# Latent keys and values of a token block from one 512-column split product

### What does this kernel compute?

```python
xn = layernorm(ctx) * ln_x_g + ln_x_b          # 1024 x 256
kv = xn @ Wkv                                  # 256 x 2048: keys, then values
k, v = kv[:, :1024], kv[:, 1024:]              # 16 heads of 64 each
kn = rmsnorm(k, kn_g)                          # over the 64 of a head
sim = einsum("bhid,bhjd->bhij", qn, kn); out = softmax(sim) @ v
```

### What was edited?

A piece is now one block of 128 tokens with the 256 key and the 256 value columns of a batch side by side: one split product of 512 columns fills the bank. Pieces are both(2i), both(2i+1), turn(i-2). ScalarE takes the values half, the keys half and the squares of the keys half out of every such bank; root and scaling stay one per pair of blocks. The weights are laid out to match, and BESIDE and KEYS of the scan are set anew.

```diff
-    BESIDE = (4, 6, 7, 11, 26, 30)
-    KEYS = (5, 6, 8, 11, 14, 17, 20, 23)
+    BESIDE = (4, 5, 8, 11, 26, 30)
+    KEYS = (4, 6, 8, 10, 13, 16, 19, 25)
...
-        shape = [P, 2, 2, KD, self.COLS]
+        shape = [P, 2, KD, 2 * self.COLS]
...
         for i in range(steps + 2):
-            self.pieces += [(what, n) for what, n in (("keys", i), ("values", i - 1), ("turn", i - 2)) if 0 <= n < steps]
+            self.pieces += [("both", n) for n in (2 * i, 2 * i + 1) if i < steps]
+            self.pieces += [("turn", n) for n in (i - 2,) if n >= 0]
...
-        b, place = n // self.STEPS + 1, n % self.STEPS
-        return b if what == "keys" and place == self.STEPS - 2 and 2 <= b < self.BATCHES else None
+        b, place = n // CC + 1, n % CC
+        return b if what == "both" and place == CC - 3 and 2 <= b < self.BATCHES else None
...
-                for s in range(2):
-                    c = 2 * (n % self.STEPS) + s
-                    rows = slice(c * P, (c + 1) * P)
-                    last = split_products(nc, bank[:, s * self.COLS:(s + 1) * self.COLS], KD,
-                                          lambda k: (self.xnT[:, k, rows], self.rest_low[:, k, rows]),
-                                          lambda k: (high[:, k, :], low[:, k, :]))
+                last = split_products(nc, bank, KD, lambda k: (self.xnT[:, k, rows], self.rest_low[:, k, rows]),
+                                      lambda k: (high[:, k, :], low[:, k, :]))
...
-            elif what == "keys":
-
-                act.wait_ge(self.done, self.pieces.index(("turn", n - self.RING)) + 1 if n >= self.RING else 4)
-                nc.scalar.copy(self.keys[:, n % self.RING], src)
-
-                wait(act, self.summed, n)
-                nc.scalar.activation(self.squares, src, ACT.Square).then_inc(self.taken, 1)
...
-            elif what == "values":
-                dst = self.v[:, first:first + 2, b * self.COLS:(b + 1) * self.COLS]
-                src = src.rearrange("p (c n) -> p c n", c=2)
+            elif what == "both":
+                pair, side, cols = n // 2, n % 2, slice(n % 2 * self.COLS, (n % 2 + 1) * self.COLS)
+                b, c = n // CC, n % CC
+                nc.scalar.copy(self.v[:, c, b * self.COLS:(b + 1) * self.COLS], src[:, self.COLS:])
+                if side == 0:
+
+                    act.wait_ge(self.done, self.pieces.index(("turn", pair - self.RING)) + 1 if pair >= self.RING else 4)
+                    wait(act, self.summed, pair)
+                nc.scalar.copy(self.keys[:, pair % self.RING, cols], src[:, 0:self.COLS])
+                nc.scalar.activation(self.squares[:, cols], src[:, 0:self.COLS], ACT.Square).then_inc(self.taken, 1)
...
-            if what == "keys":
-                sizes = self.sizes[:, n % 2].rearrange("p c h -> p (c h)")
-
-                wait(dve, self.rooted, n - 1)
+            if what == "both" and n % 2 == 1:
+                pair = n // 2
+                sizes = self.sizes[:, pair % 2].rearrange("p c h -> p (c h)")
+
+                wait(dve, self.rooted, pair - 1)
                 dve.wait_ge(self.taken, i + 1)
```

More of the change, by code:

```diff
@@ L900, in load_weights @@
         if b >= 2:
-            sp.wait_ge(self.done, self.pieces.index(("values", self.STEPS * (b - 1) - 1)) + 1)
-        sp.dma_start(self.weights[:, b % 2].rearrange("p s k n -> p (s k n)"), self.env.ins["latent_weights"][b])\
+            sp.wait_ge(self.done, self.pieces.index(("both", 2 * self.STEPS * (b - 1) - 1)) + 1)
+        sp.dma_start(self.weights[:, b % 2].rearrange("p k n -> p (k n)"), self.env.ins["latent_weights"][b])\
             .then_inc(self.weights_in[b % 2], 16)
@@ L909, in scalar_weights @@
         if b >= 2:
-            act.wait_ge(self.done, self.pieces.index(("values", self.STEPS * (b - 1) - 1)) + 1)
+            act.wait_ge(self.done, self.pieces.index(("both", 2 * self.STEPS * (b - 1) - 1)) + 1)
         self.nc.scalar.copy(self.high[:, b % 2], self.weights[:, b % 2]).then_inc(self.weights_high, 1)
@@ L993, in tensor_pieces @@
             else:
-                b, side = n // self.STEPS, 0 if what == "keys" else 1
-                high, low = self.high[:, b % 2, side], self.low[:, b % 2, side]
+                b, c = n // CC, n % CC
+                high, low, rows = self.high[:, b % 2], self.low[:, b % 2], slice(c * P, (c + 1) * P)
                 pe.wait_ge(self.weights_split, b + 1)
                 pe.wait_ge(self.rows_split, 4)
-                for s in range(2):
-                    c = 2 * (n % self.STEPS) + s
-                    rows = slice(c * P, (c + 1) * P)
-                    last = split_products(nc, bank[:, s * self.COLS:(s + 1) * self.COLS], KD,
-                                          lambda k: (self.xnT[:, k, rows], self.rest_low[:, k, rows]),
-                                          lambda k: (high[:, k, :], low[:, k, :]))
+                last = split_products(nc, bank, KD, lambda k: (self.xnT[:, k, rows], self.rest_low[:, k, rows]),
+                                      lambda k: (high[:, k, :], low[:, k, :]))
             last.then_inc(self.done, 1)
@@ L1011, in scalar_pieces @@
             src = self.bank(i)
-            b, first = n // self.STEPS, n % self.STEPS * 2
             if what == "rows":
                 nc.scalar.copy(self.rows_part(self.xnT, n), src)
-                dst = self.rows_part(self.rest, n)
-            elif what == "keys":
-                act.wait_ge(self.done, self.pieces.index(("turn", n - self.RING)) + 1 if n >= self.RING else 4)
-                nc.scalar.copy(self.keys[:, n % self.RING], src)
-                wait(act, self.summed, n)
-                nc.scalar.activation(self.squares, src, ACT.Square).then_inc(self.taken, 1)
+                nc.scalar.copy(self.rows_part(self.rest, n), src).then_inc(self.taken, 1)
+            elif what == "both":
+                pair, side, cols = n // 2, n % 2, slice(n % 2 * self.COLS, (n % 2 + 1) * self.COLS)
+                b, c = n // CC, n % CC
+                nc.scalar.copy(self.v[:, c, b * self.COLS:(b + 1) * self.COLS], src[:, self.COLS:])
[4 more added lines that the diff above has]
+                nc.scalar.activation(self.squares[:, cols], src[:, 0:self.COLS], ACT.Square).then_inc(self.taken, 1)
                 if self.next_weights(what, n):
                     self.scalar_weights(act, self.next_weights(what, n))
-                continue
-            elif what == "values":
-                dst = self.v[:, first:first + 2, b * self.COLS:(b + 1) * self.COLS]
-                src = src.rearrange("p (c n) -> p c n", c=2)
-            else:
-                dst = self.kT[:, 2 * b:2 * b + 2, first * P:(first + 2) * P]
-                src = src.rearrange("p (a n) -> p a n", a=2)
-            nc.scalar.copy(dst, src).then_inc(self.taken, 1)
+            else:
+                b, first = n // self.STEPS, n % self.STEPS * 2
+                nc.scalar.copy(self.kT[:, 2 * b:2 * b + 2, first * P:(first + 2) * P], src.rearrange("p (a n) -> p a n", a=2))\
+                    .then_inc(self.taken, 1)
     def rows_part(self, turned, n):
@@ L1043, in gpsimd_pieces @@
                 nc.gpsimd.tensor_tensor(low, rows, high, ALU.subtract).then_inc(self.rows_split, 1)
-            elif what == "keys":
+            elif what == "both" and n % 2 == 1:
+                pair = n // 2
                 if self.next_weights(what, n):
                     self.low_weights(pool, nc.gpsimd, self.next_weights(what, n))
-                sizes, roots = (t[:, n % 2].rearrange("p c h -> p (c h)") for t in (self.sizes, self.roots))
+                sizes, roots = (t[:, pair % 2].rearrange("p c h -> p (c h)") for t in (self.sizes, self.roots))
                 shape = [P, 2 * self.BH]
-                pool.wait_ge(self.clamped, n + 1)
+                pool.wait_ge(self.clamped, pair + 1)
                 nc.gpsimd.tensor_tensor(roots, sizes, env.half_less[:].broadcast_to(shape), ALU.pow).then_inc(self.rooted, 1)
-                pool.wait_ge(self.rooted, n + 1)
-                keys = self.by_heads(self.keys[:, n % self.RING])
+                pool.wait_ge(self.rooted, pair + 1)
+                keys = self.by_heads(self.keys[:, pair % self.RING])
                 nc.gpsimd.tensor_tensor(keys, keys, roots.unsqueeze(2).broadcast_to([*shape, LD]), ALU.mult)\
@@ L1059, in vector_pieces @@
         for i, what, n in self.todo("vector", upto):
-            if what == "keys":
-                sizes = self.sizes[:, n % 2].rearrange("p c h -> p (c h)")
-                wait(dve, self.rooted, n - 1)
+            if what == "both" and n % 2 == 1:
+                pair = n // 2
+                sizes = self.sizes[:, pair % 2].rearrange("p c h -> p (c h)")
+                wait(dve, self.rooted, pair - 1)
                 dve.wait_ge(self.taken, i + 1)
                 nc.vector.tensor_reduce(sizes, self.by_heads(self.squares), AX.X, ALU.add).then_inc(self.summed, 1)
-                dve.wait_ge(self.summed, n + 1)
```

(5 more changed lines are left out.)

### Where does the old version spend its time?

One profiled execution on the slowest core, in us unless ns is written; L12 is line 12 of the kernel. 1 busy time (PEld: TensorE's weight loads), 2 busy tenths in 40 slices (PEclk: granted clock), 3 DMA queues, 4 the chain that ended last, 5 costly groups with the idle time before them and its releaser, 6 DMA issues. The chain is left out here.

```text
span 465.8 us, 6993 instructions; the slowest of 8 cores (458.7 to 465.8 us)
## 1 busy us (share of the span) xinstructions
PE 399.5 (86%) x2882; PEld 252.8 (54%) x2882; DVE 206.0 (44%) x412; ACT 164.2 (35%) x281; POOL 78.8 (17%) x73
## 2 busy tenths in 40 slices
PE   0968599989999888989968879979887998998996
PEld 0556485788655565846744523427534665364353
DVE  0258527994612035455506674141314543364610
ACT  0236435564722234565403521131123541233211
POOL 0005412575620108400000000000000001210000
PEclk9998759999999999999989989999899999899999
DMA  7996201011999994600009999992300003590720
GB/s 147 344 343 217 92 23 68 1 46 28 219 350 337 348 343 154 265 1 2 1 1 279 319 314 350 284 362 74 124 0 0 1 3 121 194 319 8 236 96 6
DMA packets 12192, 74.79 MB, mean 161 GB/s; under 512 B 1408, under 2 KB 1792, under 8 KB 4608
## 3 DMA queue, kind: packets, MB, share of 16 engines
q1 hardware_dynamic: 12016, 74.21, 49.2%
q10 hardware_dynamic: 144, 0.13, 0.1%
HBM read 74.27 MB, written 0.07 MB: 160 GB/s over the span
## 5 line engine op out<-in xcount | busy, mean ns | idle before, releaser
L193 POOL TENSOR_TENSOR ln_rstd<-ln_mv,half_less 64x1 f32<-64x1 f32 x15 | 8.2, 545 | 252.8 <-DVE ln_mv L186 252.8
L140 PE MATMUL psum<-lk_weights_high,lk_xnT_part 128*128 128x256 f32 x128 | 38.7, 302 | 3.0 <-ACT lat_v L1032 2.7
L141 PE MATMUL psum<-lk_weights_part,lk_xnT_part 128*128 128x256 f32 x128 | 36.5, 286 | 0.0
L142 PE MATMUL psum<-lk_weights_high,ctxT_part 128*128 128x256 f32 x128 | 36.5, 285 | 0.0
L151 PE MATMUL psum<-weight_ring,hT 128*64 128x512 f32 (+1 forms) x148 | 33.6, 579 | 1.0 <-DMA weight_ring<-in_stream 0.6
L1051 POOL TENSOR_TENSOR lk_roots<-lk_sizes,half_less 128x8 f32<-128x8 f32 x16 | 26.2, 1636 | 42.0 <-DVE lk_sizes L1067 42.0
L140 PEld LDWEIGHTS psum<-lk_weights_high,lk_xnT_part 128*128 128x128 f32 x128 | 24.8, 193 | 9.0 <-ACT lat_v L1032 4.6
L142 PEld LDWEIGHTS psum<-lk_weights_high,ctxT_part 128*128 128x128 f32 x128 | 24.9, 194 | 0.0
L141 PEld LDWEIGHTS psum<-lk_weights_part,lk_xnT_part 128*128 128x128 f32 x128 | 24.7, 193 | 0.0
L159 PE MATMUL psum<-consts 128*128 128x512 f32 x46 | 22.4, 608 | 2.0 <-PEq L2741 2.0
L151 PEld LDWEIGHTS psum<-weight_ring,hT 128*64 128x64 f32 x148 | 10.5, 136 | 17.2 <-issue 14.5
(11 more groups left out here) (455 smaller groups left out, 824.9 us busy)
## 6 DMA issues: line engine op xcount, KB each, us to landing
weight_ring<-in_stream SPq DMA_DIRECT2D x41, 1024.0 KB, 14.2
more_weights<-in_stream SPq DMA_DIRECT2D x11, 1024.0 KB, 15.1
params<-in_params SPq DMA_DIRECT2D x2, 1210.0 KB, 18.7
weight_ring<-in_stream SPq DMA_DIRECT2D x4, 512.0 KB, 12.6
lk_weights<-in_latent_weights SPq DMA_DIRECT2D x4, 512.0 KB, 13.9
moe_b<-in_b SPq DMA_DIRECT2D x2, 768.0 KB, 13.2
more_weights<-in_stream SPq DMA_DIRECT2D x2, 768.0 KB, 11.4
ctxT<-in_ctxT SPq DMA_DIRECT2D x2, 512.0 KB, 10.8
```

Source lines behind the costliest of these rows:

```text
L140: nc.tensor.matmul(out, sh, mh, start=(k == 0), stop=False)
L141: nc.tensor.matmul(out, sh, ml, start=False, stop=False)
L142: last = nc.tensor.matmul(out, sl, mh, start=False, stop=(k == chunks - 1))
```

### What were the times without the change?

| what | value |
|---|---|
| time, three runs | 470.27, 471.5, 495.71 us; median 471.5 us |
| profiled execution: its own time | 467.66 us |
| its span, slowest core | 465.8 us |
| PE busy | 399.5 us (86%) |
| PEld busy | 252.8 us (54%) |
| DVE busy | 206.0 us (44%) |
| ACT busy | 164.2 us (35%) |
| POOL busy | 78.8 us (17%) |
| split matmuls, lines 140 to 142 | 384 of 128x256; 38.7 + 36.5 + 36.5 us busy |
| copies out: lines 1019, 1022, 1032 (lat_v) | 16 each of 128x512: 585, 602, 586 ns |
| 80 to 100 us: PE, DVE, ACT busy | 18.80, 19.32, 12.79 us |

### What did the forecast say?

TensorE was taken to set the pace, nearly always busy; -1.5 us (opening), +0 to +2 (loop) and +2.2 (tail) gave about +1.5 us, so 473 us, range 467.5 to 478.

### Faster or slower?

New time over old: 1.045, so slower.

The changed kernel takes 491.8 us (median of four runs, 487.9 to 492.8) against 470.9 us of the kernel before in the same measurement: a ratio of 1.045, 95% interval 1.036 to 1.053. It is slower by 21 us. The profiled execution took 491.51 us, with a span of 489.7 us on the slowest core. Forecast were 473 us and a range from 467.5 to 478. In the profiled executions of the later runs TensorE of some cores was granted 0.81 of its clock for some 75 us late in the span, and clocks and spans of further executions, the kernel before included, fit that, so ratios leave the most disturbed ones out.

A forecast was written before the change was run, and what follows sets the result against it.

The forecast's parts named there:

- the scan's opening: Start of the scan: one product piece fewer ahead of the turn of dtx gives back 1 to 2 us.
- the sum: Whole kernel: -1.5 us at the scan's start, +0 to +2 in the steady loop, +2.2 before the scores; about +1.5 us.
- a loop: Steady run of block pairs: level or 0.1 to 0.2 us per pair slower; +0 to +2 us, partly hidden.
- the tail: Latent layer before the scores: last keys leave TensorE late, their chain delays the last turn; 2 to 2.5 us lost.
- 512 columns save little: Split matmuls: 0.213 to 0.224 us each at 512 columns, saving 0.14 to 0.27 us per block pair.
- three short evictions: ScalarE after a turn: three 256-column evictions take about 1.0 us against 0.6, so 0.3 to 0.4 us more wait per pair.

### Why was the prediction wrong?

The main cause of the slowdown is not what a piece costs but where the renumbered pieces fall: two bounds that name pieces by index let through other work than before. One, up to which GpSimd works in the scan, was set anew from 20 to 19 while the piece that it had to cover moved from 19 to 21; the other, the list of the latent layer, was left as it was. An ordinary core lost 17.4 us, 10.0 in the experts and 7.4 in the latent layer. With the split of the third weight batch moved back into the scan the experts' stretch fell from 79.6 to 74.8 us; with the latent layer's list raised from (45, 48, 50) to (46, 49, 50) its stretch fell from 27.4 to 20.1 us, where it was 20.0 before. Both together give back 12 us on such a core, and the device time was 482.4 us beside 474.9 of the kernel before on the same chip, where the changed kernel alone stands at 491.8 beside 470.9. With the scan's opening put back as well the kernel took 480.8 us beside 473.5.

- **The term that was missing from the sum, and the step that decided.** The prediction added up an opening, a loop and a tail, and looked at the bounds only where TensorE's own pieces moved. It did not ask up to which index GpSimd goes in the scan. The split of the third weight batch hangs on the piece with index 21 and the bound is 19. So the split waited for the next norm, TensorE stood 4.33 us, then ran at half clock, and the norm's own operation took 2.42 us instead of 0.40 beside GpSimd.
- **That the tail costs 2 to 2.5 us because the last keys leave TensorE late.** The place was right, the term mis-sized by a factor of three (7.4 us on an ordinary core, 7.5 on the slowest). It was priced as the wait for one chain. On the slowest core the runs show 2.71 us of that wait, 2.6 us for scores at half clock behind it (6.29 us against 3.70), and 1.7 us for the latent projections at half clock (5.35 us against 3.65). Those follow a wait of TensorE for the latent rows, 2.1 us instead of 0.6, which ends just ahead of this stretch: the first part of the list now held one product and a turn instead of two products. And the loss was not inherent: two indices take it back.
- **That 512 columns save little, as a matmul is already bound by its columns.** Right, and the saving was even overrated: 0.230 us from start to start where 0.213 to 0.224 was forecast, so 0.07 us per pair of blocks and not 0.14 to 0.27.
- **That three short evictions cost the next product 0.3 to 0.4 us more wait, and a pair of blocks 0 to 0.2 us.** Right for the wait, 0.59 us against 0.24. A pair takes 4.07 us, 0.3 us more than most pairs before (3.77) and 0.17 more than the mean of four of them (3.90). The Trainium skill, "ScalarE: Activation LUTs", section "What ACT_TABLE_LOAD costs", gives an ACTIVATE a fixed 186 ns besides 0.833 ns per element and an overlap of about 93 ns back to back; that makes 399 and 612 ns for 256 and 512 columns, as an estimate. The trace agrees within 30 ns, with copies of 256 columns of 371 ns that start 0.27 us apart where 512 columns take 586 ns, starting 0.49 us apart.
- **That the scan's opening gives back 1 to 2 us, by one product piece fewer ahead of a transpose.** The term was right, but the scan did not end earlier for it. The first scan operation started 1.3 us earlier against its layer's begin, and with the second piece put back there alone the stretch grew from 60.6 to 61.9 us. But the scan's output product stands behind 16 product pieces in either kernel; it started 58.7 us after the layer's begin in both, although what it reads was ready 0.9 us earlier after the change. So the pieces ahead of it, now 0.2 to 0.3 us dearer per pair of blocks, had used the gain up. On three of eight cores the stretch became 64.9 us, with 10.2 us at half clock after the first scan operation, for which the sum had nothing.
- **That the clock stays as it was.** The sum had no term for it. The mean granted clock fell from 0.960 on the slowest core to 0.923. Of the 11.3 us between the slowest core (489.7 us) and an ordinary one (478.4), 8.5 lie in the scan and after the attention, where it ran longer at half clock. With TensorE kept busy through the 4.3 us stop, the fall behind it did not come (granted clock 1.00 from 110 to 120 us, against 0.83). The Trainium skill, "TensorE: Matmul & The Clock Gate", section "What's actually happening", says that the default state is throttled and activity releases it; the trace agrees, in that each new stretch at half clock in the experts, at the latent projections and before the scores follows an idle TensorE (4.33, 2.1 and 2.71 us). The fall in the scan is not explained by that: the longest wait just ahead of it was 0.76 us, and cores without the fall had the same wait.

Left open: 5 us of the experts' stretch remained with both places mended. Two things are read from the traces of that kernel and of the one before. TensorE's waits in the stretch sum to 8.7 us instead of 4.7, of which 1.8 us are one wait for GpSimd's scaling of keys; and one product piece more, some 1.4 us, lies ahead of the latent rows. That one wait may well be the same bound again: the edit moved the split alone and left the bound at 19, so the root and scaling of the keys with index 21 still stood behind the next norm, while GpSimd was idle for 3.4 us ahead of it. Raising the bound itself was not tried, nor another list for the experts, nor the evictions alone. It is not shown either what makes the clock fall in the scan on some cores: with a second product piece put back there none of eight fell, but the kernel took 499.5 us beside 473.5.

### What carries over to other kernels?

When a schedule names work by an index into a list and the list changes, go through every user of every index, engine by engine, and ask what each bound now lets through; a side product that hangs on one piece (here the split of the next weights) is what gets lost. In a kernel bound by TensorE, count a wait for itself and for the work behind it at half clock: here a wait of 2.7 us cost 4.6 us on one core and 5.3 on the slowest. Widening a matmul halves its instructions, not its time, once the start-to-start time is near the columns; ask at once what has to be taken out of the wider bank before the next product.

### What did the hardware show that was not expected?

- A 64x256 operation of VectorE took 2.42 us instead of 0.40 when it ran beside a 2.33 us operation of GpSimd on float32 data, and 0.41 when that was moved. The Trainium skill, "Trainium Architecture — The Big Picture", section "What this means for kernel authors", says that VectorE and GpSimd contend for a shared port pair as an exclusive lock; the trace agrees, as VectorE ended only 0.15 us after GpSimd. It does not hit every operation: beside the same GpSimd operation in the kernel before, a VectorE sum over 128x1024 elements took 2.05 us, against 1.96 to 2.03 us the other three times.
- Split matmuls of float32r data of 512 columns start 0.230 us apart at full clock and 0.426 us at half clock (119.57 to 123.83 on the slowest core, ten steps). Per matmul they are 0.017 us over the columns at full clock (512 at 2.4 GHz are 0.213 us), those of 256 columns 0.011 us; at half clock nothing is over (512 at 1.2 GHz are 0.427 us).
- One stop costs different cores different amounts: behind the same idle 4.33 us of TensorE, where the weight split came late, one core ran 3.4 us at half clock and the slowest one 6.8 us.
